# Values in two runs between the feed products, the last key projection ahead of them, and TensorE steps filled to a fixed count of instructions

## The edit

TensorE now does the transpositions k11 and q11 of unit n-1 in one go, then both of the last key projections K11 and K10, and then, alternating, the first half of the feed products (`feed_out(n, 0)`), one run of value products for both groups of heads (s = 0), the second half of the feed products, and the second run (s = 1). K10 moves from bank 6 to bank 5 (a score bank, so the mask of the second tile now waits for its copy), and the second value group, `out`, k01 and q01 swap banks 6 and 7. ScalarE copies k11 and q11 ahead of the first exponential, copies K11 and K10 together, and takes all four value results behind the masks. Last, `fill` puts semaphore increments that nobody waits for into TensorE's stream: 44 at the start of the six layers and 5 or 6 in every step, behind projections, which brings each step to 1024 instructions.

```diff
+def fill(eng, counted, count):
+    for _ in range(count):
+        eng.sem_inc(counted, 1)
...
-        HOME = {"x": 1, "xn": 7, "h0": 7, "h1": 0, "h2": 3, "y": 3, "out": 6,
-                "Q00": 0, "Q01": 1, "Q10": 7, "Q11": 4, "K00": 3, "K01": 0, "K10": 6, "K11": 4,
+        HOME = {"x": 1, "xn": 7, "h0": 7, "h1": 0, "h2": 3, "y": 3, "out": 7,
+                "Q00": 0, "Q01": 1, "Q10": 7, "Q11": 4, "K00": 3, "K01": 0, "K10": 5, "K11": 4,
                 "V00": 5, "V01": 0, "V10": 7, "V11": 6,
-                "q00": 6, "q01": 6, "q10": 6, "q11": 6, "k00": 0, "k01": 7, "k10": 1, "k11": 1}
+                "q00": 6, "q01": 7, "q10": 6, "q11": 6, "k00": 0, "k01": 6, "k10": 1, "k11": 1}
         SCORE_HOME = (5, 4)
-        VALUE_HOME = ((7, 0), (7, 1))
+        VALUE_HOME = ((7, 0), (6, 1))
...
# ScalarE, put_mask
                 elif g == 0:
-                    need(act, s_sub, nth(n, SUBTRACTED, "00"))
+                    need(act, s_hk, nth(upto(n + 1), PARTS["K"], "10"))
+                    if isinstance(n, int):
+                        need(act, s_sub, nth(n, SUBTRACTED, "00"))
...
# ScalarE, step
                 if one:
+                    turn_evac(n - 1, "k11")
+                    turn_evac(n - 1, "q11")
                     exps(n - 1, 0)
-                    turn_evac(n - 1, "k11")
-                if two:
-                    o_evac(n - 2, 0, 0)
-                if one:
-                    turn_evac(n - 1, "q11")
                 if now:
                     keep_raw(n, 1, "11")
-                if one:
-                    put_mask(n - 1, 1, 0)
-                    put_mask(n - 1, 1, 1)
-                if now:
-                    norm_guess(n, 0)
                     keep_raw(n, 1, "10")
...
+                if one:
+                    put_mask(n - 1, 1, 0)
+                    put_mask(n - 1, 1, 1)
+                if now:
+                    norm_guess(n, 0)
                 if two:
+                    o_evac(n - 2, 0, 0)
                     o_evac(n - 2, 0, 1)
                     o_evac(n - 2, 1, 0)
                     o_evac(n - 2, 1, 1)
...
# TensorE: values() now loops over both groups g, feed_out(n) becomes feed_out(n, t) for one tile
# TensorE, step
                 if begin:
+                    fill(pe, i_fill, 44)
                     pe.wait_ge(a_oe, SEQS)
...
-                    need(pe, s_te, nth(n - 1, EVICTED, "k01"))
+                    need(pe, s_te, nth(n - 1, EVICTED, "q01"))
                     project(n - 1, "V", "10", old)
...
                 if one:
-                    need(pe, s_te, nth(n - 1, EVICTED, "q01"))
                     turn(n - 1, "q00")
                 if now:
                     project(n, "Q", "01", par)
+                    fill(pe, i_fill, 2)
...
                     project(n, "K", "00", par)
+                    fill(pe, i_fill, 2)
                 if one:
                     need(pe, s_te, nth(n - 1, EVICTED, "q00"))
                     project(n - 1, "V", "11", old)
+                    fill(pe, i_fill, 1 if (n - 1) % SEQS < 4 else 2)
...
                 if one:
                     need(pe, s_te, nth(n - 1, EVICTED, "k10"))
                     turn(n - 1, "k11")
+                    turn(n - 1, "q11")
+                if now:
+                    need(pe, s_hq, nth(n, PARTS["Q"], "11"))
+                    project(n, "K", "11", par)
+                    need(pe, s_sub, nth(n - 1, SUBTRACTED, "00"))
+                    project(n, "K", "10", par)
+                if three:
+                    feed_out(n - 3, 0)
                 if two:
                     need_apart(pe, i_pe, d_bd0, 16 * N_BAND[0] * (n - 1))
                     need_apart(pe, i_pe, d_bd1, 16 * N_BAND[1] * (n - 1))
                     need_apart(pe, i_pe, s_hq, nth(upto(n), PARTS["Q"], "10"))
                     need_apart(pe, i_pe, s_g, 3 * (n - 3) + 2)
-                    values(n - 2, 0, 0, par)
-                if now:
-                    need(pe, s_hq, nth(n, PARTS["Q"], "11"))
-                    project(n, "K", "11", par)
-                if one:
-                    need(pe, s_te, nth(n - 1, EVICTED, "q10"))
-                    turn(n - 1, "q11")
+                    need_apart(pe, i_pe, s_te, nth(upto(n - 1), EVICTED, "q11"))
+                    values(n - 2, 0, par)
+                if three:
+                    feed_out(n - 3, 1)
                 if two:
-                    need_apart(pe, i_pe, s_half, 2 * (n - 2) + 1)
-                    values(n - 2, 0, 1, par)
-                if three:
-                    feed_out(n - 3)
-                if two:
-                    need_apart(pe, i_pe, s_te, nth(upto(n - 1), EVICTED, "k11"))
-                    need_apart(pe, i_pe, s_oe, 4 * (n - 2) + 1)
-                    values(n - 2, 1, 0, par)
-                if now:
-                    need(pe, s_te, nth(n - 1, EVICTED, "q11"))
-                    project(n, "K", "10", par)
-                if two:
-                    need_apart(pe, i_pe, s_half, 2 * (n - 2) + 2)
-                    values(n - 2, 1, 1, par)
+                    need_apart(pe, i_pe, s_half, n - 1)
+                    values(n - 2, 1, par)
                 if one:
                     scores(n - 1, 1)
```

More of the change, by code:

```diff
@@ L146, in build @@
                  "s_o s_oe s_ve s_wo s_r1 d_sh s_lnc s_lnr s_lnn s_ln s_xn s_xne s_h s_gl s_g s_y s_xc "
-                 "s_tab s_ct s_nq s_nk s_n0 s_half d_wv1 d_bd0 d_bd1")
+                 "s_tab s_ct s_nq s_nk s_n0 s_half d_wv1 d_bd0 d_bd1 i_fill")
         S = {n: sem(n) for n in names.split()}
@@ L154, in build @@
          s_o, s_oe, s_ve, s_wo, s_r1, d_sh, s_lnc, s_lnr, s_lnn, s_ln, s_xn, s_xne, s_h, s_gl, s_g, s_y, s_xc,
-         s_tab, s_ct, s_nq, s_nk, s_n0, s_half, d_wv1, d_bd0, d_bd1) = [S[n] for n in names.split()]
+         s_tab, s_ct, s_nq, s_nk, s_n0, s_half, d_wv1, d_bd0, d_bd1, i_fill) = [S[n] for n in names.split()]
         cosp = ps[:, 2, 0:SEQ].rearrange("p (t j d) -> p t j d", t=TILES, j=2)
@@ L749, in step @@
                 if one:
+                    turn_evac(n - 1, "k11")
+                    turn_evac(n - 1, "q11")
                     exps(n - 1, 0)
-                    turn_evac(n - 1, "k11")
-                if two:
-                    o_evac(n - 2, 0, 0)
-                if one:
-                    turn_evac(n - 1, "q11")
                 if now:
                     keep_raw(n, 1, "11")
+                    keep_raw(n, 1, "10")
+                    if more:
+                        load_qkv(layer + 1, 1, d_wk)
                 if one:
@@ L762, in step @@
                     norm_guess(n, 0)
-                    keep_raw(n, 1, "10")
-                    if more:
-                        load_qkv(layer + 1, 1, d_wk)
                 if two:
+                    o_evac(n - 2, 0, 0)
                     o_evac(n - 2, 0, 1)
@@ L1320, in project, with values @@
                    start=True, stop=True).then_inc(done, 1)
[L1322 to L1337, removed]
+            def values(n, s, par):
+                for g in range(2):
+                    for t in range(TILES):
+                        for pp in range(2):
+                            for k in range(2):
+                                for r in range(2):
+                                    b = r ^ s
+                                    c = 4 * g + 2 * b + pp
+                                    h = 2 * c + k
+                                    keys = slice(2 * WIN * r, 2 * WIN * (r + 1))
+                                    wide = 2 if t and r else 3
+                                    q0 = SEQ * pp + P * t + 2 * WIN * r
+                                    last = mm(ps[DH * k:DH * k + DH, VALUE_HOME[g][b], q0:q0 + WIN * wide],
+                                              V[par][keys, t, h * DH:(h + 1) * DH], BD[keys, t, 0:wide, place(h), :],
+                                              start=(s == 0 and t == 0 and pp == 0), stop=(s == 1), skip_group_check=True)
+                    if s:
+                        last.then_inc(s_o, 1)
+                if not s:
+                    last.then_inc(s_half, 1)
             def output(n, t, g):
@@ L1366, in scores, with feed_out @@
                 last.then_inc(s_sc, 1)
[L1368 to L1375, removed]
+            def feed_out(n, t):
+                if t == 0:
+                    need(pe, s_g, 3 * n + 3)
+                for c, (_, m) in enumerate(FCH):
+                    k = m + (c == NF - 1)
+                    last = mm(home("y")[:, t * P:(t + 1) * P], H[0:k, c, t * P:(t + 1) * P], W2[0:k, c, :],
+                              start=(c == 0), stop=(c == NF - 1))
+                if t:
+                    last.then_inc(s_y, 1)
             def step(n, u, par, live, layer):
@@ L1483, in step @@
                     need(pe, s_oe, 4 * (n - 2) + 2)
-                    need(pe, s_hk, nth(upto(n), PARTS["K"], "10"))
                     output(n - 2, 0, 0)
```

## The computation

```python
def attn_layer(x, Wqkv, qs, ksc, Wo):
    q, k, v = split(x @ Wqkv)                      # 16 heads of 64
    q = l2norm(q) * qs; k = l2norm(k) * ksc        # then rotary with scales
    out = local_attention(q, k, v)                 # windows of 32, each sees itself and the one before
    return out @ Wo
def ffn_layer(x, g, bln, W1, b1, W2, b2):
    xn = layernorm(x) * g + bln
    a, gate = split(xn @ W1 + b1)                  # 341 wide each
    return a * gelu(gate) @ W2 + b2
for i in range(6):
    x = attn_layer(shift_tokens(x), ...) + x
    x = ffn_layer(shift_tokens(x), ...) + x
```

## Where the time went without the edit

| what | value |
|---|---|
| time, median of 3 | 3352.76 us |
| the profiled execution: time, span | 3348.17 us, 3346.3 us |
| TensorE matmul busy | 3189.6 us (95%), 51488 instructions |
| TensorE weight load busy | 2280.0 us (68%), overlaps the matmuls |
| VectorE, ScalarE, GpSimd busy | 2888.9 (86%), 2792.8 (83%), 2681.3 us (80%) |
| mean granted TensorE clock | 0.991 |
| chain that ended last, by engine | PE 88%, issue 4%, DVE 3%, POOL 2% |
| instruction queues | q8: 390 packets, 6.39 MB; q14: 78 packets, 0.64 MB |
| the two largest issue waits of TensorE's matmuls | scores (L1363) 59.2 us, output projection (L1341) 10.4 us |

### One profiled run, no edit

How to read it: one execution, slowest core, us unless ns; L and a number is a source line. 1 busy time by engine, 2 the same in 40 slices (tenths; PEclk the granted TensorE clock), 3 DMA queues, 4 the chain that set the end, 5 groups by cost and what they waited for, 6 DMA issues and landing times.

```text
span 3346.3 us, 128353 instructions
## 1 busy us (share of the span) xinstructions
PE 3189.6 (95%) x51488; PEld 2280.0 (68%) x51488; DVE 2888.9 (86%) x5656; ACT 2792.8 (83%) x5313; POOL 2681.3 (80%) x1798
## 2 busy tenths in 40 slices
PE   8999799999999999999999999999999999999996
PEld 5777466776666666666666767777776776666665
DVE  6999788988888888888888889999999998888884
ACT  5776588888888888887888899988999998888884
POOL 1000498999989889988988999999999998898992
PEclk9999999999999999999999999999999999999998
DMA  2000011111211111211111211112211112111112
GB/s 68 0 0 0 1 39 35 35 37 47 59 38 36 40 40 49 51 40 33 34 40 49 51 40 40 40 36 56 49 40 40 40 40 55 44 40 29 38 40 53
DMA packets 127300, 128.92 MB, mean 39 GB/s; under 512 B 62380, under 2 KB 75824, under 8 KB 126832
## 3 DMA queue, kind: packets, MB, share of 16 engines
q1 hardware_dynamic: 123232, 112.38, 13.8%
q10 hardware_dynamic: 3600, 9.50, 0.9%
HBM read 19.04 MB, written 2.10 MB: 6 GB/s over the span
## 4 chain that ended last, share of the span: by engine, by line
PE 88%; issue 4%; DVE 3%; POOL 2%; ACT 1%; DMA 1%; SPq 1%; ACTq 0%; POOLq 0%; DVEq 0%
PE ps L1319 27%; PE ps L1341 11%; PE ps L1334 9%; PE ps L1350 9%; PE ps L1363 8%; PE ps L1311 8%; PE ps L1373 4%; PE ps L1175 3%; PE ps L1167 2%; PE ps L1164 2%; PE ps L1187 1%; PE ps L1160 1%; PE ps L1200 1%; POOL area L452 1%; PE ps L1295 1%
## 5 line engine op out<-in xcount | busy, mean ns | idle before, releaser
L1319 PE MATMUL ps<-Wqkv,xsT 128*128 128x512 f32 x2304 | 1108.0, 603 | 9.0 <-DMA Wqkv<-ffn_Wqkv 3.3
L452 POOL TENSOR_TENSOR area<-area,tab 128x512 f32<-128x512 f32 x768 | 958.3, 1276 | 38.3 <-ACT area L640 37.7
L1319 PEld LDWEIGHTS ps<-Wqkv,xsT 128*128 128x128 f32 x2304 | 392.7, 191 | 312.4 <-issue 201.2
L474 POOL TENSOR_TENSOR area<-area,lsum 128x1024 f32<-128x1024 f32 x192 | 365.4, 1903 | 281.5 <-DVE lsum L938 280.0
L640 ACT ACTIVATE area<-ps 128x512 f32<-128x512 f32 x768 | 455.1, 593 | 33.7 <-PE ps L1319 33.0
L459 POOL TENSOR_TENSOR area<-area 128x1024 f32<-128x1024 f32 x192 | 451.4, 2373 | 5.9 <-DVE area L997 5.5
L459 POOL TENSOR_TENSOR AQb<-AQb,area 128x1024 f32<-128x1024 f32 x192 | 449.8, 2365 | 0.1
L645 ACT ACTIVATE area<-area 128x1024 f32<-128x1024 f32 x384 | 396.5, 1065 | 0.1
L1341 PE MATMUL ps<-Wo,area 128*128 128x128 f32 x3072 | 377.0, 281 | 10.5 <-issue 10.4
L1363 PE MATMUL ps<-kT,area 64*32 64x64 f32 x24576 | 315.1, 225 | 59.8 <-issue 59.2
L1341 PEld LDWEIGHTS ps<-Wo,area 128*128 128x128 f32 x3072 | 357.4, 195 | 20.6 <-issue 11.9
(11 more groups left out here) (124 smaller groups left out, 6559.6 us busy)
## 6 DMA issues: line engine op xcount, KB each, us to landing
BD<-area SPq DMA_DIRECT2D x1440, 64.0 KB, 2.0
Wqkv<-ffn_Wqkv ACTq DMA_DIRECT2D x12, 512.0 KB, 4.4
x2s<-x2s SPq DMA_DIRECT2D x96, 56.0 KB, 2.1
Wo<-ffn_Wo SPq DMA_DIRECT2D x6, 512.0 KB, 5.1
Wqkv<-ffn_Wqkv ACTq DMA_DIRECT2D x12, 256.0 KB, 3.1
W<-ffn_W SPq DMA_DIRECT2D x6, 341.0 KB
x2s<-x2s SPq DMA_DIRECT2D x96, 7.5 KB, 2.1
x2s<-x2s SPq DMA_DIRECT2D x96, 0.2 KB, 1.7
```

Of the source, the lines that this page charges most:

```text
L452: pool.tensor_tensor(b4[:, :, here], q4[:, :, there], s4[:, :, here], ALU.mult).then_inc((s_bq, s_bk)[j], 1)
L474: pool.tensor_tensor(p3, p3, lsum[:, 1, :].unsqueeze(2).broadcast_to([P, HEADS, 2 * WIN]), ALU.mult).then_inc(s_pn, 1)
L1319: mm(home(kind + part), xsT[:, par, t * P:(t + 1) * P], Wqkv[:, w0:w0 + 512], start=True, stop=True).then_inc(done, 1)
```

## Timing with the edit

Change in run time: -4.5%.

The change made the kernel 4.5% faster: 3203.37 us (median of four runs, 3200.21 to 3204.9) against 3354.43 us of four runs before, ratio 0.9548, 95% interval 0.9531 to 0.9565.

A forecast was written before the change was run, and what follows sets the result against it. The prediction took the six layers to be bound by TensorE. From 3352.8 us it took off 102 us for clean steps and 18 us for the new order, giving 3233 us, range 3200 to 3285.

The forecast's parts named there:

- Both mechanisms: On TensorE in the six layers: instruction fetch falling behind where matmuls are short, and a new order that saves a little more.
- Steps of two lengths, and a wait tied to a fixed count of instructions: TensorE steps of 29.21 to 31.29 us; slow ones have a wait without releaser, at a count steps miss by about 3.
- the fourth stretch of the kernel before: Fourth of four stretches of steps in the six layers: 31.29 us a step, with the wait inside the scores.
- the clean stretch of the old order: Third stretch, 13 steps of 29.21 us, only TensorE's own work; fills move the fixed place to about where it stood there.
- Taking all 91 steps at the clean length of 29.21 us: 102 us: In the six layers, all 91 steps at 29.21 us take 2658 us instead of 2760.5, 102 us less.
- What the order saves: 0.2 us a step, 18 us: In each step, joining K11 and K10 gives 0.3 us, joined values and turns perhaps 0.2; counted 0.2 us, 18 us.
- The increments cost nearly nothing: The fills in TensorE's stream run behind long projections and cost nearly nothing.

## Review

### Why the prediction was right, and where its sizes were off

The forecast was 3233 us, range 3200 to 3285; the kernel took 3203.37 us, a gain of 151 us where 120 were expected. Both mechanisms held, but neither term had its right size.

**The main cause.** The change puts the products of a step into another order and fills each of TensorE's steps to 1024 instructions with semaphore increments. The kernel got faster because TensorE's instruction stream, which arrives in blocks of 256 instructions, no longer runs dry in its densest places, and because fewer changes of product make its work shorter. Of the 146.0 us gained in 91 of the 96 steps, 79.5 us are idle time of TensorE and 66.5 us busy time. The increments alone, in the old order, took the kernel from 3354.92 to 3270.92 us; the order alone to 3325.42 us; both together to 3203.37 us. In the 91 steps between the starts of unit 4 and unit 95 that is 85.8, 25.0 and 146.0 us. The two parts help each other by 35 us, since the order has its full worth, 60.1 us, only where the stream does not run dry; without the increments it turned 15.7 us of what it saved into more waiting (104.4 us idle instead of 88.7).

**Steps of two lengths, and a wait tied to a fixed count of instructions.** The prediction read this from the waits without a releaser that wandered through the step by about 3 instructions a step. It held. With the same steps of 1024 instructions and only the increments ahead of them changed, 129 instead of 44 cost 243 us in 91 steps, and 300 instead of 44, exactly 256 more, changed them by 1.3 us. So the place counts, in blocks of 256. The waits were not the whole difference between slow and clean steps, as the prediction had it: in the slowest stretch of the kernel before 0.45 of the 2.08 us by which a step was longer than in the clean one was busy time of TensorE, and 16.4 of the 85.8 us that the increments alone took off were busy time too. That it is the fetch shows in the instruction queue: in the run with 129, TensorE went on 2.2 to 3.0 us after the start of one of its packets in each of 94 waits of more than 0.5 us, and in the kernel before 2.1 to 2.9 us after it in each of 53. The instruction queue moves 16.4 KB a packet; the Trainium skill, "Runtime: NRT & Kernel Launch", section "Instruction fetch mechanics", states refills in blocks of 16 KiB, 256 instructions, and the runs with 129 and 300 increments agree with that. It also calls the cost of crossing a block mostly hidden; here it is hidden in most places, and is not where a block is all scores: 208 us of wait in 91 steps, 2.3 us a step, in the run with 129 increments.

**What decides whether a block costs anything.** With 129 increments ahead, a boundary lay right ahead of the second tile's scores and one right behind. The scores are 256 instructions, exactly one block. They began at 558.85 us, took 1.5 us, and TensorE went on at 562.48 us: the next block was ready 3.6 us after the last boundary had been passed. In the kernel before, at 1543 us, the same span is about 3.3 us (the boundary ahead lies in the last value run, at about 1539.5 us by its record count; TensorE went on at 1542.80). In the whole change the tightest block runs from 50 records into the first value run to 42 records into the scores, 3.2 us by their start times, and shows no wait in most steps. So around the second tile's scores a block has to last some 3.2 to 3.6 us. This is not a rule for the whole step. In the fourth stretch of the kernel before (from 2775.5 us on) TensorE waited in the first tile's scores although the block ahead lasted longer:

```profile
2906.82 3.60 PE L1319 MATMUL ps<-Wqkv,xsT 128*128 128x512 f32 x8
...
2913.87 0.34 PE L1363 MATMUL ps<-kT,area 64*32 64x64 f32 x15 [1.81 <-issue]
```

The 256 instructions ahead of this wait begin at about 2906.5 us by their count and kept TensorE busy for 5.6 us, but the packet of the instruction queue started only at 2911.16 us, 0.6 us after these scores had begun. Why it starts so late there is open. That stretch is also the one of the longest steps, 31.29 us. The place was chosen from the clean stretch of the old order. It was good in the new one too, but the order had changed around it and the tightest block lasts just about what a block needs; this part was luck.

**Taking all 91 steps at the clean length of 29.21 us: 102 us.** The prediction took every step at the length of the cleanest ones. This was too large by itself. In the old order the increments gave 85.8 us and 29.39 us a step, with 8.2 us of the rest in five waits in the second steps of layers. In the new order they gave 121.0 us (30.06 to 28.73 us a step), because the new order without them waits more. The prediction took the two terms as independent, and they are not.

**What the order saves: 0.2 us a step, 18 us.** This was the term furthest off: with the increments in both orders it measured 0.66 us a step, 60.1 us. Of these, some 50 us are busy time of TensorE and 10 us idle time. The prediction put 0.3 us on joining the two last key projections, read from the lengths 1.12 and 1.88 us, which overlap the next product; by start times it is 0.19 us (2.02 to 1.83). It guessed 0.2 for the rest, and then more than halved the sum for fear of GpSimd (27.4 us of work in a step) and of later copies on ScalarE. Neither cost anything that shows: TensorE is idle for 9.2 us in all 91 steps, and GpSimd works 2504.1 of 2614.6 us. What it priced too low is that TensorE comes to the value products twice instead of four times a step. By start times in one clean step the value records take 0.31 us less, the transpositions 0.25 and the projections 0.19 less, the split feed product 0.09 more. With one more visit to the value products, inside a feed product and with nothing else changed, TensorE was busy 29.9 us longer and the 91 steps took 0.31 us each more. If a visit costs the same between projections and transpositions, which no run tried, the two that fell away are 0.62 of the 0.66 us. Standing together matters less for the keys themselves: with the projection K11 between two transpositions the pieces took 0.1 us more, and most of the 38.5 us by which the 91 steps got longer, 33.4 us, was a new wait of up to 0.42 us for ScalarE's copy of Q11. So the new order also has to leave ScalarE time for that copy.

**The increments cost nearly nothing.** True within the steps, where they stand behind projections of some 0.9 us: the old order with increments still reaches 29.0 to 29.2 us. Not true at the start, where nothing covers them: TensorE's wait ahead of the first transposition grew from 1.36 to 6.09 us with 44 of them and to 45.44 us with 300. That is 4.7 us which the whole change pays once.

**What is left.** Five issue waits, 5.2 us, always in the sixteenth and last step of a layer (unit 15, 31, ...), where the next layer's weights begin to load. The same 5 us of a step, in the step ahead of such a one and in it, with the share of the DMA engines as the number before the last, and then the wait in the timeline:

```profile
786.40:791.40 5.00, 5.00 (x115) 3.92 (x116) 4.61 (x8) 4.92 (x10) 4.86 (x4) 1.00 0.02 3
815.20:820.20 5.00, 5.00 (x125) 4.04 (x127) 4.49 (x8) 4.92 (x10) 4.72 (x4) 1.00 0.65 219
```

```profile
822.59 1.08 PE L1373 MATMUL ps<-kT,area 64*32 64x64 f32 x86 [1.16 <-issue]
```

With the DMA engines 65% busy instead of 2%, the wait comes with 86 score records left, which is the third boundary of the step. The packet of the instruction queue ahead of this boundary starts 20.6 us into this step, against 19.1 us in the step ahead; in the five steps with such a wait it starts at 19.9 to 21.2 us, in the others at 18.7 to 20.1. So the fetch is late there. That the weight load makes it late fits in place and time but was not tried by moving the load. The Trainium skill, "DMA: Bandwidth & Descriptors", section "Queues, rings and completion order", states that each DMA engine takes turns between its queues packet by packet, which would let the instruction queue fall behind in this way; no run here shows the turns themselves.

### What to carry to other kernels

In a long straight stream of short instructions, look for waits without a releaser that sit in the densest products and move by the same few instructions from one repetition to the next; they point to a fetch in blocks, and a packet of the instruction queue some 2 to 3 us ahead of the end of each wait confirms it. Bring the repeated part to a multiple of the block (here 4 x 256), then choose the offset so that no block lies wholly in dense work, and try more than one, since the time that a block needs was not the same in all places of a step. An alignment that falls badly is worse than none (3468 us against 3325 for the same order without increments). Order and alignment have to be judged together, and how often TensorE visits small-tile products counts even where no wait shows: compare start times of the same products in a clean step.

### What the runs showed of the hardware

- A block of 256 instructions, worked off in 1.5 us, was followed by 2.1 us of waiting on average, which fits a fetch that is about one such block ahead and no more. The 16.4 KB packet took 0.9 to 1.7 us, and TensorE went on 1.2 to 1.6 us after its end.
- A bare semaphore increment on TensorE costs 0.154 us where nothing covers it, 256 of them 39.35 us, some 13 times what a score record costs (1.5 us for 128).
- After some of the issue waits of 2 us the granted clock was 0.70 over the next products instead of 1.00, a mix of the two levels 1.2 and 2.4 GHz, and the 32 records of the output projection took 5.46 us instead of 3.84. That was so in 3 of the 91 steps of before, in 20 of the run with 129 increments, where every step waited, and in none after the change.
- Moving the same work in and out of the 64-row value products costs 0.31 us a visit on TensorE, with no wait shown.
